# A kernel of a recurrent layer and a feed-forward layer: the second normalisation in two whole-chunk operations with a bf16 scale, where sixteen slice-wise ones in fp32 stood

## The chip, the cores and the metric

The kernel runs on the eight cores of one Trainium2 chip, one sequence of 4096 tokens on each, with no traffic between the cores. The metric is the device time of the slowest core, in microseconds (us). Each core has TensorE (PE: matmuls, with PEld for its weight loads), VectorE (DVE), ScalarE (ACT), GpSimd (POOL) and SyncE (SP). In this kernel POOL and SP issue DMAs and compute nothing. A granted clock of 1.00 in the profile is 2.4 GHz on TensorE, and 0.50 is 1.2 GHz.

## The reference, cut to what matters

x has 8 sequences of 4096 tokens of width 1024. Two layers follow each other; the change lies in the layer norm ahead of the second.

```python
# layer 1, on ln(x): RMS norm, gated projection, three 2048x2048 products, a scan over time
xn = z * rsqrt(mean(z*z) + 1e-6) * norm_w          # z = layernorm(x)
u  = (xn @ in_w.T + in_b) * sigmoid(xn @ gate_w.T + gate_b)
b, c, d = u @ b_w.T + b_b, u @ c_w.T + c_b, u @ d_w.T + d_b
hs = scan(h = a*h + b_t)
x  = x + z + (c*hs + d) @ out_w.T + out_b
# layer 2: layer norm and a gated feed-forward
xn2 = (x - mean(x)) / sqrt(var(x) + 1e-5)
x   = x + (silu(xn2 @ wg.T) * (xn2 @ wu.T)) @ wd.T # wg, wu, wd: int32 / 127
```

## The kernel before, in words

Everything is stored transposed: features lie on the 128 partitions, tokens along the free axis. Each core takes its 4096 tokens in 8 chunks of L = 512. The width of 1024 is DK = 8 slices of 128 features, so an activation is a tile [128, 8, 512]. A chunk goes through four stages:

1. The gated projection (`s_xn` into `s_uy`), 256 matmuls of 128x128 by 128x512.
2. The b, c and d products and the scan, 768 matmuls.
3. The output projection (L492 to L520), 128 matmuls, which writes `s_x1`, the stream after layer 1, slice by slice. As each slice comes, ScalarE makes a bf16 copy and its square, and TensorE sums both over the features by a matmul with a matrix of ones. After the last, `ln_chain` (L285) turns the sums into a mean (`M2`) and a reciprocal deviation (`R2`), both [128, 512] in `s_stt` and the same on every partition: four VectorE operations, then Ln and Exp on ScalarE. Meanwhile TensorE runs 16 matmuls whose result nobody reads (L528).
4. The feed-forward. First VectorE normalises: for each slice f it subtracts the mean (L545, into one of two fp32 buffers `s_sr`) and multiplies by `R2` (L547, into the bf16 tile `s_xn2`). Then come 384 matmuls for gate and up (L556 on) and 192 for down. The first gate product, jh = 0, is accumulated over k = 0 to 7; its matmul k waits for slice k of `s_xn2` alone (L562). All later matmuls need no further wait on `s_xn2`.

The order on each engine is the order in which the program emits; `Em.emit` adds the waits, and on VectorE and ScalarE each operation also waits for the one before it on that engine. Matmuls all go through the helper `mm` (L278 in the profile), so a matmul is told by its tiles. The profile leaves out the numbers in tile names: `s_x1` and `s_x2` read as `s_x`, and `s_xn2` as `s_xn`. The weights pass through slots of `s_wa`. A slot's next load is issued when TensorE has used the slot, from POOL (L238: wout, wfg, wfu, wfd) or SP (wb, wc, wd, wug). In the first chunk all weights come as fp32 or int32 (L233) and each is written back to memory as bf16 (L224), from where later chunks read them. While the feed-forward runs, VectorE and TensorE also prepare the next chunk's first normalisation (`FB_SCHED`).

Of the kernel before, what the change touches and what calls it, by code (L numbers as in the profile page):

```python
# [7 lines left out]
BF16 = mybir.dt.bfloat16  # L8
I32 = mybir.dt.int32
AF = mybir.ActivationFunctionType  # L10
# [3 lines left out]
P = 128  # L14
# [3 lines left out]
DK = DM // P  # L18
IK = INNER // P
HK = HID // P  # L20
L = 512
# [117 lines left out]
def build_nc(n_chunks=8):  # L139
    toks = n_chunks * L  # L140
    nc = bass.Bass("TRN2", target_bir_lowering=False)
# [14 lines left out]
    with contextlib.ExitStack() as ctx:  # L156
        e = ctx.enter_context
# [9 lines left out]
        s_x1 = e(nc.sbuf_tensor("s_x1", [P, DK, L], F32))  # L167
        s_x2 = e(nc.sbuf_tensor("s_x2", [P, DK, L], F32))
        s_xn = e(nc.sbuf_tensor("s_xn", [P, DK, L], BF16))
        s_xn2 = e(nc.sbuf_tensor("s_xn2", [P, DK, L], BF16))  # L170
        s_stt = e(nc.sbuf_tensor("s_stt", [P, 7, L], F32))
        s_sr = e(nc.sbuf_tensor("s_sr", [P, 2, L], F32))
        s_uy = e(nc.sbuf_tensor("s_uy", [P, 2 * IK * L], BF16))
        s_bsb = e(nc.sbuf_tensor("s_bsb", [P, 2, L], F32))
        s_hs = e(nc.sbuf_tensor("s_hs", [P, 2, L], F32))
# [12 lines left out]
        M1, R1, RMS1, M2, R2, T0c, Vc = range(7)  # L188

        em = Em()  # L190
# [15 lines left out]
        def slot_used(role, seq, tok):  # L206
            occ.setdefault(slot_of(role, seq), {}).setdefault(role, []).append(tok)
# [34 lines left out]
        def flush_wb(roles):  # L242
# [16 lines left out]
            waits=[tok_bias], inc="S")  # L259
# [5 lines left out]
        xn2_war = [None]  # L265
        x2_war = [None] * DK
        scr_war = [None]
        r_war = [None, None]
# [12 lines left out]
                b.w = tok  # L281
            return tok

        def ln_chain(b_sum, b_sq, mc, rc_col, rms_col, ln):
            m_ = s_stt[:, mc]  # L285
            t0 = s_stt[:, T0c]
            v_ = s_stt[:, Vc]
            tok_m = em.emit("V", (lambda m_=m_, b=b_sum: lambda v: v.tensor_scalar(
                m_, pbank[b][:], 1.0 / DM, None, ALU.mult))(),
                waits=[banks[b_sum].w, scr_war[0]], inc="V")  # L290
            banks[b_sum].r = tok_m
            tok_t0 = em.emit("V", (lambda t0=t0, b=b_sq: lambda v: v.tensor_scalar(
                t0, pbank[b][:], 1.0 / DM, None, ALU.mult))(),
                waits=[banks[b_sq].w], inc="V")
            banks[b_sq].r = tok_t0
            em.emit("V", (lambda v_=v_, m_=m_: lambda v: v.scalar_tensor_tensor(
                v_, m_, -1.0, m_, ALU.mult, ALU.mult))())
            tok_vp = em.emit("V", (lambda v_=v_, t0=t0: lambda v: v.scalar_tensor_tensor(
                v_, t0, EPS_LN, v_, ALU.add, ALU.add))(), inc="V")
            em.emit("S", (lambda t0=t0, v_=v_: lambda s: s.activation(  # L300
                t0, v_, AF.Ln))(), waits=[tok_vp])
            tok_r = em.emit("S", (lambda rc_col=rc_col, t0=t0: lambda s: s.activation(  # L302
                s_stt[:, rc_col], t0, AF.Exp, scale=-0.5))(),
                waits=[r_war[ln]], inc="S")
            tok_rms = None
            if rms_col is not None:
                tok_rc = em.emit("S", (lambda v_=v_, t0=t0: lambda s: s.activation(
                    v_, t0, AF.Exp, scale=-1.0))(), inc="S")
                tok_q = em.emit("V", (lambda v_=v_: lambda v: v.tensor_scalar(
                    v_, v_, -EPS_LN, 1.0 + EPS_RMS, ALU.mult, ALU.add))(),  # L310
                    waits=[tok_rc], inc="V")
                em.emit("S", (lambda t0=t0, v_=v_: lambda s: s.activation(
                    t0, v_, AF.Ln))(), waits=[tok_q])
                tok_rms = em.emit("S", (lambda rms_col=rms_col, t0=t0: lambda s: s.activation(
                    s_stt[:, rms_col], t0, AF.Exp, scale=-0.5))(), inc="S")
            scr_war[0] = tok_rms if tok_rms is not None else tok_r
            return tok_m, tok_r, tok_rms
# [78 lines left out]
        for c in range(n_chunks):  # L396
# [6 lines left out]
            for jg in range(IK):  # L403
                gg, off = jg // 2, 128 * (jg % 2)
                bu, bg = jg % 2, 2 + jg % 2
                for k in range(DK):
                    mm(bu, wug_in[:, gg % 2, k, off:off + 128], s_xn[:, k, :],
                       k == 0, k == DK - 1,
                       waits=([tok_wug_i[gg], tok_xn[k]] if jg == 0 else
                              ([tok_wug_i[gg]] if k == 0 else [])),  # L410
                       inc=(k == DK - 1))
                slot_used("wug_in", gg, banks[bu].w)
                for k in range(DK):
                    mm(bg, wug_g[:, gg % 2, k, off:off + 128], s_xn[:, k, :],
                       k == 0, k == DK - 1,
                       waits=[tok_wug_g[gg]] if k == 0 else [],
                       inc=(k == DK - 1))
                slot_used("wug_g", gg, banks[bg].w)
                if jg % 2 == 1 and gg + 2 < DK:
# [6 lines left out]
                    waits=[banks[bg].w, gsb_war[jg % 2]], inc="S")  # L426
# [3 lines left out]
                    waits=[banks[bu].w, tok_sig], inc="V")  # L430
# [11 lines left out]
            for j in range(IK):  # L442
                bb_, bc_, bd_ = j % 2, 2 + j % 2, 4 + j % 2
                for k in range(IK):
                    mm(bb_, wview("wb", j, IK)[:, k, :], u_v[:, k, :], k == 0, k == IK - 1,
                       waits=[tok_wb[j], tok_u[-1]] if k == 0 else [], inc=(k == IK - 1))
# [4 lines left out]
                    waits=[banks[bb_].w, tok_scan[j - 2] if j >= 2 else None], inc="S")  # L451
# [3 lines left out]
                    waits=[tok_bsb, tok_a], inc="V")  # L455
                em.emit("V", (lambda j=j: lambda v: v.tensor_copy(
                    s_h[:, j:j + 1], s_hs[:, j % 2, L - 1:L]))())
                for k in range(IK):
                    mm(bc_, wview("wc", j, IK)[:, k, :], u_v[:, k, :], k == 0, k == IK - 1,
                       waits=[tok_wc[j]] if k == 0 else [], inc=(k == IK - 1))  # L460
# [4 lines left out]
                    waits=[banks[bc_].w, tok_yv[j - 2] if j >= 2 else None], inc="S")  # L465
                for k in range(IK):
                    mm(bd_, wview("wd", j, IK)[:, k, :], u_v[:, k, :], k == 0, k == IK - 1,
                       waits=[tok_wd[j]] if k == 0 else [], inc=(k == IK - 1))
# [6 lines left out]
                elif j == IK - 2:  # L475
# [4 lines left out]
                    waits=[tok_csb], inc="V")  # L480
# [3 lines left out]
                    waits=[banks[bd_].w], inc="V")  # L484
# [7 lines left out]
            for j in range(DK):  # L492
# [10 lines left out]
                if j + 4 < DK:  # L503
# [4 lines left out]
                    waits=[banks[bo].w, tok_ob], inc="V")  # L508
                tok_cp2[j] = em.emit("S", (lambda j=j: lambda s: s.activation(  # L509
                    ua0[:, j], s_x1[:, j], AF.Identity))(),  # L510
                    waits=[tok_x1[j]], inc="S")
# [3 lines left out]
                if j >= 1:  # L515
                    mm(2, s_ones[:], ua0[:, j - 1], j - 1 == 0, j - 1 == DK - 1,
                       waits=[tok_cp2[j - 1]], inc=True)
                if j >= 2:
                    mm(3, s_ones[:], ua1[:, j - 2], j - 2 == 0, j - 2 == DK - 1,
                       waits=[tok_sq2[j - 2]], inc=True)  # L520
            mm(2, s_ones[:], ua0[:, DK - 1], False, True,
               waits=[tok_cp2[DK - 1]], inc=True)
            for j in (DK - 2, DK - 1):
                mm(3, s_ones[:], ua1[:, j], False, j == DK - 1,
                   waits=[tok_sq2[j]], inc=True)
            tok_m2, tok_r2, _ = ln_chain(2, 3, M2, R2, None, 1)
            dtok = None
            for i in range(16):  # L528
                dtok = em.emit("T", (lambda i=i: lambda t: t.matmul(
# [2 lines left out]
                    waits=[banks[6].r] if i == 0 else [],  # L532
                    inc="T" if i == 15 else None)
            xn_war[0] = dtok
            tok_wfg, tok_wfu = {}, {}
# [3 lines left out]
            tok_wfd = {}  # L539
            for j in range(2):  # L540
                tok_wfd[j] = load_w("wfd", j, j, c)
            tok_xn2 = [None] * DK
            for f in range(DK):
                sl = f % 2
                em.emit("V", (lambda f=f, sl=sl: lambda v: v.tensor_sub(  # L545
                    s_sr[:, sl], s_x1[:, f], s_stt[:, M2]))(), waits=[tok_m2])
                tok_xn2[f] = em.emit("V", (lambda f=f, sl=sl: lambda v: v.tensor_mul(  # L547
                    s_xn2[:, f], s_sr[:, sl], s_stt[:, R2]))(),
                    waits=[tok_r2, xn2_war[0]], inc="V")
            r_war[1] = tok_xn2[-1]  # L550

            if c == 0:
                flush_wb({"wug_in", "wug_g", "wb", "wc", "wd", "wout"})
# [2 lines left out]
            for jh in range(HK):  # L556
                gh, off = jh // 2, 128 * (jh % 2)
                bg_, bu_ = jh % 2, 2 + jh % 2
                for k in range(DK):
                    mm(bg_, wfg_v[:, gh % 2, k, off:off + 128], s_xn2[:, k, :],  # L560
                       k == 0, k == DK - 1,
                       waits=([tok_wfg[gh], tok_xn2[k]] if jh == 0 else  # L562
                              ([tok_wfg[gh]] if k == 0 else [])),
                       inc=(k == DK - 1))
                slot_used("wfg", gh, banks[bg_].w)
                for k in range(DK):
                    mm(bu_, wfu_v[:, gh % 2, k, off:off + 128], s_xn2[:, k, :],
                       k == 0, k == DK - 1,
                       waits=[tok_wfu[gh]] if k == 0 else [],
                       inc=(k == DK - 1))  # L570
                slot_used("wfu", gh, banks[bu_].w)
                if jh % 2 == 1 and gh + 2 < 12:
                    g2 = gh + 2
                    tok_wfg[g2] = load_w("wfg", g2, g2, c)
                    tok_wfu[g2] = load_w("wfu", g2, g2, c)
                if st_next is not None and jh == 12:
                    emit_stats1_mms(st_next)
                tok_silu = em.emit("S", (lambda jh=jh, bg_=bg_: lambda s: s.activation(  # L578
                    s_gsb[:, jh % 2], pbank[bg_][:], AF.Silu, scale=FFS))(),
                    waits=[banks[bg_].w, sg_war[jh % 2]], inc="S")  # L580
                tok_h[jh] = em.emit("V", (lambda jh=jh, bu_=bu_: lambda v: v.scalar_tensor_tensor(  # L581
                    hf_v[:, jh, :], pbank[bu_][:], 1.0, s_gsb[:, jh % 2],
                    ALU.mult, ALU.mult))(),
                    waits=[banks[bu_].w, tok_silu], inc="V")
                banks[bg_].r = tok_h[jh]
                banks[bu_].r = tok_h[jh]
                sg_war[jh % 2] = tok_h[jh]
                if st_next is not None and 14 <= jh < 14 + DK:
                    emit_sq1(st_next, jh - 14)
# [9 lines left out]
            for j in range(DK):  # L599
# [13 lines left out]
                if j + 2 < DK:  # L613
# [4 lines left out]
                    waits=[banks[bo].w, x2_war[j]], inc="V")  # L618
# [3 lines left out]
                    waits=[tok_x2[j]])  # L622
# [100 lines left out]
```

How the kernel before makes its waits and increments, by code:

```python
    def replay(self, stream, eng, semh):  # L106
        for fn, waits, tok, amt in self.streams[stream]:
            for sem, val in waits:
                eng.wait_ge(semh[sem], val)
            inst = fn(eng) if fn is not None else None
            if tok is not None:
                inst.then_inc(semh[tok[0]], amt)
```

## Time and profile before

| | us |
|---|---|
| median of 3 runs (lowest, highest) | 3510.84 (3507.16, 3513.09) |
| the profiled execution | 3511.13 |
| its span, slowest of 8 cores (core 4) | 3509.4 |
| its cores | 3486.3 to 3509.4 |
| TensorE busy | 3148.9 (90%) |
| VectorE busy | 1062.1 (30%) |
| ScalarE busy | 537.0 (15%) |

All rows are of core 4, the slowest. The span runs from the first to the last instruction on the core. A busy TensorE is not TensorE at its peak: at half clock a matmul takes twice as long and counts as busy for all of it. "Idle before" is the time an engine stood still just ahead of an instruction, with what ended the wait. The mean granted clock over the span is 0.970.

### The profile page before, as it was taken

What the parts mean: (1) busy time and instruction counts of PE and PEld (TensorE: products, weight loads), DVE (VectorE), ACT (ScalarE), POOL (GpSimd) and SP (SyncE); (2) the same over time, 40 slices, a digit from 0 to 9 for tenths busy, and PEclk for the clock granted to TensorE, in tenths of its full rate; (3) what the DMA queues carried; (4) which work ended last, traced back from release to release, by engine and by line L of the source; (5) the groups of instructions that cost most, each with busy time, mean ns of one, the idle gap of its engine ahead of it and who ended that gap; (6) DMA issues with size and microseconds to landing.
All of it is one profiled execution on the core that took longest, in us unless ns stands there. A gap on an engine that the chain in (4) does not pass through costs nothing.

```text
span 3509.4 us, 39434 instructions; the slowest of 8 cores (3486.3 to 3509.4 us)
## 1 busy us (share of the span) xinstructions
PE 3148.9 (90%) x13924; PEld 1394.5 (40%) x14208; DVE 1062.1 (30%) x1546; ACT 537.0 (15%) x794; POOL 204.6 (6%) x388
## 2 busy tenths in 40 slices
PE   2787776899899999999899998999999998999989
PEld 0333332344344444444344443444444443444434
DVE  3222314222342222422333223422224223332231
ACT  0111210111211121111211112111211112111120
POOL 0011010000100001000010001000010000100010
PEclk9999998999999999999999999999999999999999
DMA  5899997543445433554245434464334542444333
GB/s 108 187 219 221 224 220 176 186 152 126 133 146 194 154 123 124 175 174 152 96 150 195 153 114 132 144 204 151 126 121 170 178 150 102 145 166 158 115 128 129
DMA packets 153840, 545.81 MB, mean 156 GB/s; under 512 B 17456, under 2 KB 17456, under 8 KB 153648
## 3 DMA queue, kind: packets, MB, share of 16 engines
q1 hardware_dynamic: 98352, 325.16, 27.1%
q0 software_dynamic: 55296, 218.13, 24.4%
q8 instruction: 116, 1.90, 0.2%
q14 instruction: 76, 0.62, 0.1%
HBM read 526.44 MB, written 73.40 MB: 171 GB/s over the span
## 4 chain that ended last, share of the span: by engine, by line
PE 71%; DMA 16%; DVE 9%; issue 2%; ACT 1%; DVEq 0%; SPq 0%; another core or an unknown queue 0%; ACTq 0%; POOLq 0%; POOL 0%
PE pb L278 71%; DMA s_wa<-dw_wd 3%; DMA s_wa<-cw_wug_in 2%; DMA cw_wd<-s_wa 2%; DMA s_wa<-dw_wfu 2%; DMA cw_wfu<-s_wa 1%; DVE s_xn L358 1%; DVE s_xn L547 1%; DVE s_sr L354 1%; DVE s_sr L356 1%; DVE s_w L367 1%; DMA s_x<-x 1%; DVE s_sr L545 1%; DMA s_wa<-dw_wug_g 1%; DMA cw_wfd<-s_wa 1%
## 5 line engine op out<-in xcount | busy, mean ns | idle before, releaser
L278 PE MATMUL pb<-s_uy,s_wa 128*128 128x512 bf16 x8531 | 1903.7, 381 | 126.7 <-DVE s_x L615 25.6
L278 PE MATMUL pb<-s_xn,s_wa 128*128 128x512 bf16 x5017 | 1165.5, 390 | 178.0 <-DVE s_xn L547 81.6
L278 PEld LDWEIGHTS pb<-s_uy,s_wa 128*128 128x128 bf16 x8704 | 849.2, 98 | 1171.6 <-issue 170.7
L278 PEld LDWEIGHTS pb<-s_xn,s_wa 128*128 128x128 bf16 x5120 | 508.6, 100 | 832.3 <-issue 264.9
L581 DVE SCALAR_TENSOR_TENSOR s_uy<-pb,s_gsb 128x512 bf16<-128x512 f32 x192 | 132.7, 691 | 560.6 <-PE pb L278 542.3
L452 DVE TENSOR_TENSOR_SCAN s_hs<-s_a,s_h,s_bsb 128x512 f32<-128x512 f32 x128 | 164.3, 1284 | 442.7 <-ACT s_bsb L448 441.5
L427 DVE SCALAR_TENSOR_TENSOR s_uy<-pb,s_bias,s_gsb 128x512 bf16<-128x512 f32 x128 | 96.1, 751 | 404.5 <-ACT s_gsb L423 399.0
L448 ACT ACTIVATE s_bsb<-pb,s_bias 128x512 f32<-128x512 f32 x128 | 88.0, 688 | 815.6 <-PE pb L278 790.7
L578 ACT ACTIVATE s_gsb<-pb 128x512 f32<-128x512 f32 x192 | 114.7, 597 | 577.0 <-PE pb L278 549.6
L481 DVE SCALAR_TENSOR_TENSOR s_uy<-pb,s_bias,s_yv 128x512 bf16<-128x512 f32 x128 | 96.2, 751 | 267.7 <-PE pb L278 254.5
L478 DVE TENSOR_TENSOR s_yv<-s_csb,s_hs 128x512 f32<-128x512 f32 x128 | 88.6, 692 | 251.6 <-ACT s_csb L462 251.6
L423 ACT ACTIVATE s_gsb<-pb,s_bias 128x512 f32<-128x512 f32 x128 | 88.0, 687 | 373.0 <-PE pb L278 358.6
L462 ACT ACTIVATE s_csb<-pb,s_bias 128x512 f32<-128x512 f32 x128 | 88.0, 687 | 364.9 <-PE pb L278 351.1
L238 POOL DMA_DIRECT2D s_wa<-cw_wout x56 | 29.6, 530 | 1769.4 <-PE pb L278 1768.7
L505 DVE SCALAR_TENSOR_TENSOR s_x<-pb,s_ob,s_w 128x512 f32<-128x512 f32 x64 | 48.1, 751 | 197.6 <-PE pb L278 194.9
L615 DVE SCALAR_TENSOR_TENSOR s_x<-pb,s_x 128x512 f32<-128x512 f32 x64 | 44.2, 691 | 142.3 <-PE pb L278 135.5
L238 POOL DMA_DIRECT2D s_wa<-cw_wfg x84 | 44.5, 530 | 566.2 <-PE pb L278 526.0
L278 PE MATMUL pb<-s_xbf,s_ones 128*128 128x512 bf16 x125 | 36.1, 411 | 40.7 <-DVE s_xbf L328 40.5
L509 ACT ACTIVATE s_uy<-s_x 128x512 bf16<-128x512 f32 x64 | 40.3, 629 | 199.6 <-DVE s_x L505 199.6
L423 ACT ACT_TABLE_LOAD x8 | 10.3, 1283 | 324.3 <-PE pb L278 324.3
L547 DVE TENSOR_TENSOR s_xn<-s_sr,s_stt 128x512 bf16<-128x512 f32 x64 | 44.3, 692 | 22.3 <-ACT s_stt L302 16.5
L358 DVE SCALAR_TENSOR_TENSOR s_xn<-s_sr,s_nw,s_stt 128x512 bf16<-128x512 f32 x64 | 48.1, 751 | 7.4 <-DVE s_sr L356 1.5
(44 smaller groups left out, 643.3 us busy)
## 6 DMA issues: line engine op xcount, KB each, us to landing
s_wa<-cw_wb SPq DMA_DIRECT2D x112, 512.0 KB, 3.3
s_wa<-cw_wc SPq DMA_DIRECT2D x112, 512.0 KB, 3.3
s_wa<-cw_wd SPq DMA_DIRECT2D x112, 512.0 KB, 3.3
s_wa<-cw_wfg POOLq DMA_DIRECT2D x84, 512.0 KB, 3.8
s_wa<-cw_wfu POOLq DMA_DIRECT2D x84, 512.0 KB, 4.8
s_wa<-cw_wfd POOLq DMA_DIRECT2D x56, 768.0 KB, 5.3
s_wa<-cw_wug_in SPq DMA_DIRECT2D x56, 512.0 KB, 4.1
s_wa<-cw_wug_g SPq DMA_DIRECT2D x56, 512.0 KB, 4.6
```

Of the source, the lines that this page charges most:

```text
L278: lambda t: t.matmul(pbank[bi][:], lh, rh, start=st, stop=sp))(),
L358: tok = em.emit("V", (lambda f=f, sl=sl: lambda v: v.scalar_tensor_tensor(s_xn[:, f], s_sr[:, sl], s_nw[:, f:f + 1], s_stt[:, RMS1], ALU.m ...
L423: tok_sig = em.emit("S", (lambda jg=jg, bg=bg: lambda s: s.activation(s_gsb[:, jg % 2], pbank[bg][:], AF.Sigmoid, bias=s_bias[:, 16 + jg:1 ...
L427: tok_u[jg] = em.emit("V", (lambda jg=jg, bu=bu: lambda v: v.scalar_tensor_tensor(u_v[:, jg, :], pbank[bu][:], s_bias[:, jg:jg + 1], s_gsb ...
L448: tok_bsb = em.emit("S", (lambda j=j, bb_=bb_: lambda s: s.activation(s_bsb[:, j % 2], pbank[bb_][:], AF.Identity, bias=s_bias[:, 32 + j:3 ...
L452: tok_scan[j] = em.emit("V", (lambda j=j: lambda v: v.tensor_tensor_scan(s_hs[:, j % 2], s_a[:, j:j + 1].broadcast_to((P, L)), s_bsb[:, j ...
L462: tok_csb = em.emit("S", (lambda j=j, bc_=bc_: lambda s: s.activation(s_csb[:, j % 2], pbank[bc_][:], AF.Identity, bias=s_bias[:, 48 + j:4 ...
L478: tok_yv[j] = em.emit("V", (lambda j=j: lambda v: v.tensor_mul(s_yv[:, j % 2], s_csb[:, j % 2], s_hs[:, j % 2]))(), waits=[tok_csb], inc="V")
L481: tok_y[j] = em.emit("V", (lambda j=j, bd_=bd_: lambda v: v.scalar_tensor_tensor(y_v[:, j, :], pbank[bd_][:], s_bias[:, 64 + j:65 + j], s_ ...
L547: tok_xn2[f] = em.emit("V", (lambda f=f, sl=sl: lambda v: v.tensor_mul(s_xn2[:, f], s_sr[:, sl], s_stt[:, R2]))(), waits=[tok_r2, xn2_war[ ...
L578: tok_silu = em.emit("S", (lambda jh=jh, bg_=bg_: lambda s: s.activation(s_gsb[:, jh % 2], pbank[bg_][:], AF.Silu, scale=FFS))(), waits=[b ...
L581: tok_h[jh] = em.emit("V", (lambda jh=jh, bu_=bu_: lambda v: v.scalar_tensor_tensor(hf_v[:, jh, :], pbank[bu_][:], 1.0, s_gsb[:, jh % 2], ...
```

## The change

`ln_chain` gets an optional place for the reciprocal deviation. For the second normalisation this is a new bf16 tile `s_r2b` [128, 512], so that ScalarE's Exp writes bf16 there and not fp32 into `s_stt`. The eight subtractions become one over the whole [128, 8, 512] tile, with the mean repeated along the slices, and it writes bf16 straight into `s_xn2`. The eight multiplications become one, in place on `s_xn2`, with both inputs and the output in bf16. The first gate matmul waits for that one operation. The difference is rounded to bf16 before it is multiplied.

```diff
+        s_r2b = e(nc.sbuf_tensor("s_r2b", [P, L], BF16))
...
-        def ln_chain(b_sum, b_sq, mc, rc_col, rms_col, ln):
+        def ln_chain(b_sum, b_sq, mc, rc_col, rms_col, ln, rc_out=None):
...
-            tok_r = em.emit("S", (lambda rc_col=rc_col, t0=t0: lambda s: s.activation(
-                s_stt[:, rc_col], t0, AF.Exp, scale=-0.5))(),
+            rdst = s_stt[:, rc_col] if rc_out is None else rc_out
+            tok_r = em.emit("S", (lambda rdst=rdst, t0=t0: lambda s: s.activation(
+                rdst, t0, AF.Exp, scale=-0.5))(),
                 waits=[r_war[ln]], inc="S")
...
-            tok_m2, tok_r2, _ = ln_chain(2, 3, M2, R2, None, 1)
+            tok_m2, tok_r2, _ = ln_chain(2, 3, M2, R2, None, 1, rc_out=s_r2b[:])
...
-            tok_xn2 = [None] * DK
-            for f in range(DK):
-                sl = f % 2
-                em.emit("V", (lambda f=f, sl=sl: lambda v: v.tensor_sub(
-                    s_sr[:, sl], s_x1[:, f], s_stt[:, M2]))(), waits=[tok_m2])
-                tok_xn2[f] = em.emit("V", (lambda f=f, sl=sl: lambda v: v.tensor_mul(
-                    s_xn2[:, f], s_sr[:, sl], s_stt[:, R2]))(),
-                    waits=[tok_r2, xn2_war[0]], inc="V")
-            r_war[1] = tok_xn2[-1]
+            m2_b = s_stt[:, M2:M2 + 1].broadcast_to((P, DK, L))
+            r2_b = s_r2b[:].rearrange("p (o t) -> p o t", o=1).broadcast_to((P, DK, L))
+            em.emit("V", (lambda m2_b=m2_b: lambda v: v.tensor_sub(
+                s_xn2[:], s_x1[:], m2_b))(), waits=[tok_m2, xn2_war[0]])
+            tok_xn2w = em.emit("V", (lambda r2_b=r2_b: lambda v: v.tensor_mul(
+                s_xn2[:], s_xn2[:], r2_b))(), waits=[tok_r2], inc="V")
+            r_war[1] = tok_xn2w
...
-                       waits=([tok_wfg[gh], tok_xn2[k]] if jh == 0 else
+                       waits=([tok_wfg[gh], tok_xn2w] if jh == 0 and k == 0 else
```

VectorE in the first chunk, from the last operation of `ln_chain` to the feed-forward, before. S is ScalarE's semaphore, V VectorE's own, T TensorE's.

```order
L298 SCALAR_TENSOR_TENSOR s_stt<-s_stt 128x512 [waits V]
L545 TENSOR_TENSOR s_sr<-s_x,s_stt 128x512 [waits V]
L547 TENSOR_TENSOR s_xn<-s_sr,s_stt 128x512 [waits V,S]
L545 TENSOR_TENSOR s_sr<-s_x,s_stt 128x512 [waits V]
L547 TENSOR_TENSOR s_xn<-s_sr,s_stt 128x512 [waits V]
...
L545 TENSOR_TENSOR s_sr<-s_x,s_stt 128x512 [waits V]
L547 TENSOR_TENSOR s_xn<-s_sr,s_stt 128x512 [waits V]
L581 SCALAR_TENSOR_TENSOR s_uy<-pb,s_gsb 128x512 [waits V,T,S] x15
```

The same place now:

```order
L297 SCALAR_TENSOR_TENSOR s_stt<-s_stt 128x512 [waits V]
L299 SCALAR_TENSOR_TENSOR s_stt<-s_stt 128x512 [waits V]
L546 TENSOR_TENSOR s_xn<-s_x,s_stt 128x4096 [waits V]
L548 TENSOR_TENSOR s_xn<-s_xn,s_r2b 128x4096 [waits V,S]
L581 SCALAR_TENSOR_TENSOR s_uy<-pb,s_gsb 128x512 [waits V,T,S] x15
```

Sixteen operations on 512 elements a partition have become two on 4096; the wait for ScalarE's reciprocal stood after the first eighth of the subtractions and stands after all of them.

TensorE at the start of the same feed-forward, before. G0 and G1 are the semaphores of the DMAs that load the first gate and up weights.

```order
L529 MATMUL pb<-s_xn,s_ones 128x512 x16
L278 MATMUL pb<-s_xn,s_wa 128x512 [waits G0,V]
L278 MATMUL pb<-s_xn,s_wa 128x512 [waits V] x7
L278 MATMUL pb<-s_xn,s_wa 128x512 [waits G1]
L278 MATMUL pb<-s_xn,s_wa 128x512 x23
```

And now:

```order
L531 MATMUL pb<-s_xn,s_ones 128x512 x16
L279 MATMUL pb<-s_xn,s_wa 128x512 [waits G0,V]
L279 MATMUL pb<-s_xn,s_wa 128x512 x7
L279 MATMUL pb<-s_xn,s_wa 128x512 [waits G1]
L279 MATMUL pb<-s_xn,s_wa 128x512 x23
```

The seven matmuls behind the first have lost their own waits on VectorE. No instruction has moved on TensorE, ScalarE, POOL or SP.

## Rows read from the trace of the kernel before

**Rows 1.** The page: the span, and the busy time of TensorE (PE).
```profile
span 3509.4 us, 39434 instructions; the slowest of 8 cores (3486.3 to 3509.4 us)
...
PE 3148.9 (90%) x13924; PEld 1394.5 (40%) x14208; DVE 1062.1 (30%) x1546; ACT 537.0 (15%) x794; POOL 204.6 (6%) x388
```

**Rows 2.** Waits, whole span: engine, line, releaser: us in total, times, longest.
```profile
PE pb L278 <- DVE s_xn L547: 81.6, 64, 3.0
...
PE pb L278 <- DVE s_x L615: 25.6, 12, 3.2
```

**Rows 3.** Timeline, last chunk: start us, us, engine, line, operation [idle before <-releaser].
```profile
3357.52 3.61 PE L529 MATMUL pb<-s_xn,s_ones 128*128 128x512 bf16 x16
...
3360.34 0.69 DVE L545 TENSOR_TENSOR s_sr<-s_x,s_stt 128x512 f32<-128x512 f32 x1
...
3362.33 0.63 ACT L302 ACTIVATE s_stt<-s_stt 128x512 f32<-128x512 f32 x1
3363.06 0.69 DVE L547 TENSOR_TENSOR s_xn<-s_sr,s_stt 128x512 bf16<-128x512 f32 x1 [2.03 <-ACT s_stt L302]
...
3363.90 0.58 PE L278 MATMUL pb<-s_xn,s_wa 128*128 128x512 bf16 x1 [2.76 <-DVE s_xn L547]
...
3374.20 0.69 DVE L547 TENSOR_TENSOR s_xn<-s_sr,s_stt 128x512 bf16<-128x512 f32 x1
...
3375.04 3.57 PE L278 MATMUL pb<-s_xn,s_wa 128*128 128x512 bf16 x8 [1.00 <-DVE s_xn L547]
...
3375.84 0.15 PEld L278 LDWEIGHTS pb<-s_xn,s_wa 128*128 128x128 bf16 x1 [0.28 <-issue]
3376.27 0.15 PEld L278 LDWEIGHTS pb<-s_xn,s_wa 128*128 128x128 bf16 x1 [0.28 <-issue]
```

**Rows 4.** Groups by line and shape: count | busy us, mean ns | idle before.
```profile
L452 DVE TENSOR_TENSOR_SCAN s_hs<-s_a,s_h,s_bsb 128x512 f32<-128x512 f32 x128 | 164.3, 1284 | 442.7 <-ACT s_bsb L448 441.5 <-DVE s_xbf L328 1.2
...
L545 DVE TENSOR_TENSOR s_sr<-s_x,s_stt 128x512 f32<-128x512 f32 x64 | 44.3, 692 | 7.4 <-DVE s_xn L547 0.9
...
L339 DVE TENSOR_TENSOR s_xbf<-s_xbf 128x512 bf16<-128x512 bf16 x64 | 27.2, 426 | 7.9 <-PE pb L278 1.2 <-DVE s_uy L581 0.9 <-DVE s_xbf L328 0.2
```

**Rows 5.** Timeline of ScalarE in the b/c/d stage of a middle chunk.
```profile
836.37 0.69 ACT L462 ACTIVATE s_csb<-pb,s_bias 128x512 f32<-128x512 f32 x1 [2.77 <-PE pb L278]
...
846.73 0.69 ACT L462 ACTIVATE s_csb<-pb,s_bias 128x512 f32<-128x512 f32 x1 [2.77 <-PE pb L278]
```

**Rows 6.** Windows, last chunk: us, busy (x) by engine, PEclk, DMA share, GB/s.
```profile
core 4: us, PE busy (x) PEld busy (x) DVE busy (x) ACT busy (x) POOL busy (x), PEclk, DMA share, GB/s
3364.00:3368.00 4.00, 1.65 (x3) 0.21 (x2) 3.48 (x6) 0.00 (x0) 0.00 (x0) 0.50 0.03 12
...
3381.00:3385.00 4.00, 4.00 (x20) 1.79 (x19) 0.69 (x1) 0.60 (x1) 1.06 (x2) 1.00 0.36 122
```

**Rows 7.** The same columns in the chunk before it.
```profile
2965.20:2967.90 2.70, 2.70 (x7) 1.08 (x8) 0.00 (x0) 1.88 (x2) 0.00 (x0) 0.51 0.00 0
2967.90:2971.00 3.10, 3.10 (x16) 1.37 (x14) 0.69 (x1) 0.58 (x1) 0.13 (x1) 1.00 0.00 0
```

**Rows 8.** The same columns around the start of the second chunk.
```profile
640.00:648.70 8.70, 0.00 (x0) 0.00 (x0) 0.00 (x0) 0.00 (x0) 0.00 (x0) 0.50 1.02 304
648.70:653.60 4.90, 4.86 (x12) 1.81 (x13) 0.00 (x0) 0.00 (x0) 0.00 (x0) 0.50 0.56 227
653.60:657.00 3.40, 3.40 (x17) 1.50 (x16) 0.75 (x1) 0.69 (x1) 0.00 (x0) 0.99 0.02 5
```

**Rows 9.** The same columns in the feed-forward stage of the first chunk.
```profile
421.00:425.00 4.00, 1.38 (x3) 0.21 (x2) 3.48 (x6) 0.00 (x0) 0.00 (x0) 0.50 1.07 222
...
439.00:449.00 10.00, 3.55 (x16) 1.44 (x15) 1.38 (x2) 0.60 (x1) 2.11 (x4) 0.82 1.00 228
449.00:560.00 111.00, 92.07 (x377) 38.63 (x384) 20.97 (x34) 15.12 (x24) 9.00 (x17) 0.92 0.92 210
```

**Rows 10.** Timeline of TensorE at the start of a middle chunk.
```profile
1063.48 36.89 PE L278 MATMUL pb<-s_xn,s_wa 128*128 128x512 bf16 x160 [3.14 <-DMA s_wa<-cw_wug_in]
```

## The prediction

> **What bounds the kernel now.** I read the page first. TensorE is busy for 3148.9 of 3509.4 us, 90% [rows 1]; VectorE, the engine that the change relieves, is not the bound on average. So VectorE matters only where TensorE waits for it. The waits of the whole span say where: TensorE stood still 81.6 us in 64 waits for L547, the multiplication of the second normalisation, and no other releaser costs it more; the down projection's L615, for one, has 25.6 us [rows 2]. 64 is 8 chunks of 8 slices, the loop that the change rewrites. 10.2 us a chunk is 0.29% of the time, 81.6 us is 2.3%.
>
> The timeline of the last chunk shows the wait from inside [rows 3]. The sixteen unread matmuls end at 3361.13 (3357.52 + 3.61). VectorE starts the first subtraction at 3360.34, waits 2.03 us for ScalarE's Exp (L302, ends 3362.96), starts the first multiplication at 3363.06 and the eighth at 3374.20. Those are 14 operations apart, so one takes 11.14/14 = 0.796 us: 0.692 busy [rows 4] and 0.10 between two. TensorE receives one slice every 1.59 us, does a matmul with it and waits again; only at 3375.04, with the eighth, does it run on. From the first subtraction to that matmul: 3375.04 - 3360.34 = **14.70 us**.
>
> The windows add the clock. Through this sparse stretch it is 0.50 [rows 6], the lower level of 1.2 GHz, and it stays there for a while after the work is dense: in the last chunk the weight loads still come 0.43 us apart at 3376 [rows 3], and at 3381 to 3385 it is 1.00 [rows 6]. One chunk earlier the low clock lasts 2.7 us from the start of the dense work [rows 7].
>
> **What is added, removed and moved.** No instruction moves on TensorE, ScalarE or either DMA queue; only VectorE's sixteen operations become two, and seven waits of matmuls go.
>
> *The subtraction.* It reads and writes as now (one operand and the mean in fp32), on eight times the elements. Rows 4 have two operations of this kind on 512 elements: all fp32 inputs 692 ns, all bf16 426 ns. The difference, 266 ns, is what halving the ticks saves, so 512 ticks are 532 ns and the fixed part is 160 ns. For 4096 elements: 160 + 8 x 532 = 4416 ns. It starts where the first subtraction starts (+0), since its inputs are the same, and ends at +4.42. The reciprocal is there at +2.62 (3362.96 - 3360.34), so the 2.03 us wait for ScalarE vanishes behind the subtraction. What is late next is VectorE itself.
>
> *The multiplication.* It starts at +4.42 + 0.10 = +4.52. All three tensors are bf16, as in the 426 ns row. If it runs at that rate: 160 + 4 x 532 = 2288 ns, end at +6.81. If it runs at the fp32 row's rate: 4416 ns, end at +8.94. No row has an operand repeated over slices, so these are the two ends; the nearest row is the bf16 one and I take 2.29. VectorE's work falls by 16 x 0.69 - 6.70 = 4.4 us a chunk, which is worth nothing by itself.
>
> The Trainium skill (Vector Engine (DVE) Microarchitecture Reference, section 5.1 on performance modes) grants two elements a cycle to a two-source operation when every tensor has 2-byte elements and unit step in the innermost dimension, and asks nothing of the outer one. By that rule a slice repeated along the outer dimension keeps the doubled rate, 2.29 us; no run here has shown it yet.
>
> *TensorE.* From the end of a multiplication to the matmul is 3375.04 - 3374.89 = 0.15 us [rows 3]. The first matmul now starts at +6.96. It no longer has seven done when it starts running on: those seven, hidden behind VectorE before, now stand in line. Their price at full clock is 10.36 us for 48 matmuls (two evacuations of c one j apart, which is 3 x 16 matmuls) [rows 5], 0.216 each, 1.51 in all.
>
> *The clock.* The idle stretch ahead of the first matmul grows from 2.76 to 3367.30 - 3361.13 = 6.2 us. That would cost if the clock were high today, but it is 0.50 across the stage already. What counts is how long it stays low once the matmuls are dense, now from +6.96 and before from +14.70. After an idle stretch of over 8.7 us with no matmul at all, at the second chunk's start, it was low for 4.9 us of dense work and then 0.99 [rows 8]. In the last chunk it is at most 3381 - 3375.04 = 6.0, one chunk earlier 2.7 [rows 6, 7]. So a full pause brings no longer tail than the sparse matmuls do. I take the same tail in both kernels. A microsecond of tail costs half a microsecond, so tails 3.3 us apart move a chunk by 1.65 either way; over seven chunks much of this averages out.
>
> The Trainium skill (TensorE: Matmul & The Clock Gate, the section on why this matters for your kernels) says to keep idle gaps between bursts of matmuls short, or the clock halves. Read against this change it forbids gathering eight waits into one. The row says the clock is halved with the gaps spread out too, so the rule is already broken and changes nothing in the sum.
>
> *Sum for a chunk:* 14.70 - 6.96 - 1.51 = **6.23 us**.
>
> *How many chunks pay.* In seven of eight, DMA has nothing to say here: its share is 0.03 at 3364 to 3368 [rows 6], so the weights are in. The gain should stay, since loads, evacuations and the next chunk's preparation are all released by TensorE's progress. At the next chunk's start TensorE waits 3.14 us for a wug_in load [rows 10]; that load hangs on slots which TensorE frees and moves with it. In the first chunk the DMA engines are full, 1.07 beside the normalisation, 1.00 and 0.92 behind it [rows 9]: weights come in four bytes and are written back. An earlier TensorE will wait for them sooner. The bounds are 0 and 6.2 us; I take 0, the row of a full DMA.
>
> Total 7 x 6.23 = 43.6 us. From the profiled execution's 3511.1 that is 3467.5; it stands 0.3 above the median of the runs, 3510.8, so I say **3467 us**, 1.2% faster.
>
> **Rivals.**
>
> *The multiplication stays at one element a cycle* (the change doesn't do all it says). For it: no row with a repeated bf16 operand. Against: the bf16 row. Costs 4.42 - 2.29 = 2.13 us a chunk, 7 x 4.10 = 28.7 us gained: 3482.
>
> *More than I count.* The first chunk pays too (6.2), or the clock survives the pause, since it falls only some time after TensorE goes quiet; for that, the low tail is saved, about half of 4.4 us, 15 us over seven chunks. Against the second: at 6.2 us the pause is longer than today's 2.76, and the low clock covers today's already. 3461 with the first alone, 3452 with the second alone.
>
> *The gain is given back to a transfer.* TensorE reaches the end of the feed-forward 6 us earlier and waits there for wug_in [rows 10] or for the down weights. For it: that wait exists. Against: it is 3.14 us, and the loads are issued by TensorE's own progress. If all is lost, 3505 to 3511; I name 3508.
>
> *Slower: the long operations run at the rate of the scan.* The one VectorE operation here with a repeated operand beside two others is the scan, L452: 1284 ns for 512 elements [rows 4], 160 fixed and 1124 for the ticks. If repeating an operand cost that rate, one long operation takes 160 + 8 x 1124 = 9152 ns, two 18.3, the first matmul starts at +18.55, and with 1.51 it is 20.06 against 14.70: 5.4 us lost a chunk, 7 x 5.4 = 37.5, 3549. It becomes a loss once the two take more than 14.70 - 0.25 - 1.51 = 12.94 us together (6.70 forecast). Against it: a scan feeds each result into the next element, which neither of these does.
>
> **How the numbers follow.** Forecast 76%; multiplication at single rate 11%; more than counted 6%; given back 4%; scan's rate 3%. A measurement of this kernel can tell about 0.2%, 7 us, from no change: faster is 76 + 11 + 6 = 93%, within it the "given back" 4%, slower 3%. The forecast's own range comes from the tails (a mean of 0.8 us a chunk either way is 6 us), the first chunk (6 down) and the run's own spread: 3457 to 3476. To leave out no more than two in ten it must reach the single-rate case: 3456 to 3484.
>
> **What would show it.** Right: in each chunk one subtraction near 4.42 us and one multiplication near 2.29 with no wait for ScalarE between; TensorE's wait for VectorE ahead of the feed-forward 8 times near 6.2 us, about 49 us in all where 81.6 stood; matmuls running on from the first; low clock for 3 to 6 us behind it; chunks 1 to 7 shorter by about 6 us, and the first one's gain eaten by longer DMA waits. Wrong: a multiplication of 4.4 us; a low clock of 7 us or more after the matmuls start; TensorE's waits for wug_in or wfd grown in the later chunks by what the normalisation gave.

## The result and the profile after

| | before | after |
|---|---|---|
| median | 3510.8 us | 3469.5 us |
| the profiled execution | 3511.1 | 3470.4 |
| its span, slowest core | 3509.4 | 3468.5 |
| the mean over its eight cores | 3498.7 | 3460.5 |

The ratio is 0.9888, with a 95% interval of 0.9871 to 0.9905: the change makes the kernel 1.1% faster, and 3467 was forecast. (Ratios here and below leave out executions in which the cores of a die ran at a lower clock.)

The page of the changed kernel (its slowest core is core 2) answers to [rows 1]:

```profile
span 3468.5 us, 39154 instructions; the slowest of 8 cores (3448.4 to 3468.5 us)
...
PE 3128.1 (90%) x13924; PEld 1392.0 (40%) x14208; DVE 1027.0 (30%) x1434; ACT 536.8 (15%) x794; POOL 203.8 (6%) x388
```

VectorE has 112 instructions fewer, 14 for each of 8 chunks, and 35 us less work: 4.4 a chunk. TensorE's waits, against [rows 2]:

```profile
PE pb L279 <- DVE s_xn L548: 50.5, 8, 6.6
...
PE pb L279 <- DMA s_wa<-cw_wug_in: 20.1, 6, 12.2
PE pb L279 <- DMA s_wa<-dw_wfg: 18.3, 3, 16.2
PE pb L279 <- DMA s_wa<-dw_wfu: 17.3, 8, 3.8
PE pb L279 <- DMA s_wa<-dw_wfd: 16.8, 3, 6.9
```

The same rows before, for the four loads:

```profile
PE pb L278 <- DMA s_wa<-dw_wfd: 24.8, 4, 8.3
PE pb L278 <- DMA s_wa<-cw_wug_in: 21.1, 6, 12.4
...
PE pb L278 <- DMA s_wa<-dw_wfg: 12.9, 5, 6.7
...
PE pb L278 <- DMA s_wa<-dw_wfu: 10.9, 6, 3.4
```

Eight waits for the multiplication in place of 64, 6.3 us each. The wait for wug_in is no longer than before. The dw rows belong to the first chunk, more on them below. The groups of VectorE's two long operations:

```profile
L546 DVE TENSOR_TENSOR s_xn<-s_x,s_stt 128x4096 bf16<-128x4096 f32 x8 | 35.4, 4425 | 0.8
L548 DVE TENSOR_TENSOR s_xn<-s_xn,s_r2b 128x4096 bf16<-128x4096 bf16 x8 | 18.3, 2292 | 1.4 <-DVE s_xn L546 1.4
```

And the timeline of the last chunk, against [rows 3]:

```profile
3325.50 3.61 PE L531 MATMUL pb<-s_xn,s_ones 128*128 128x512 bf16 x16
...
3328.32 4.42 DVE L546 TENSOR_TENSOR s_xn<-s_x,s_stt 128x4096 bf16<-128x4096 f32 x1
...
3330.31 0.63 ACT L304 ACTIVATE s_r2b<-s_stt 128x512 bf16<-128x512 f32 x1
3332.92 2.29 DVE L548 TENSOR_TENSOR s_xn<-s_xn,s_r2b 128x4096 bf16<-128x4096 bf16 x1 [0.17 <-DVE s_xn L546]
...
3335.36 6.93 PE L279 MATMUL pb<-s_xn,s_wa 128*128 128x512 bf16 x23 [6.24 <-DVE s_xn L548]
```

Forecast from the subtraction's start: reciprocal at +2.62, multiplication at +4.52, first matmul at +6.96. Found: +2.62, +4.60, +7.04. ScalarE is done long before the subtraction is; TensorE stands still in one piece and then runs on. The clock behind it, against [rows 6]:

```profile
core 2: us, PE busy (x) PEld busy (x) DVE busy (x) ACT busy (x) POOL busy (x), PEclk, DMA share, GB/s
3330.00:3335.00 5.00, 0.00 (x0) 0.00 (x0) 4.83 (x2) 0.85 (x2) 0.00 (x0) 0.68 0.31 128
3335.00:3338.60 3.60, 3.24 (x8) 1.20 (x9) 0.21 (x1) 0.00 (x0) 0.00 (x0) 0.50 0.02 7
3338.60:3342.00 3.40, 3.35 (x16) 1.56 (x16) 0.69 (x1) 1.88 (x2) 0.00 (x0) 1.00 0.00 0
```

It falls during the pause and is full again 3.2 us after the first matmul. Over the 56 starts of a feed-forward from the second chunk on (seven on each core), the stretch of dense matmuls at half clock is 2.7 to 6.0 us long, 4.0 in the mean; before it was 2.7 to 6.0, 4.6 in the mean.

**Where the time went**, cut at the weight load of the first unread matmul (L529 before, L531 after), which stands just ahead of the change in each chunk; this is the chunk's mark. Means over the eight cores of one profiled execution each:

| us | start to chunk 1's mark | chunk 1's to 2's | each step, chunks 2 to 8 | chunk 8's mark to the end | span |
|---|---|---|---|---|---|
| before | 406.8 | 480.0 | 410.27 | 150.3 | 3498.7 |
| after | 409.8 | 482.7 | 404.02 | 143.9 | 3460.5 |
| difference | +3.0 | +2.7 | -6.25 (six of them) | -6.4 | -38.2 |

The seven later chunks give 6 x 6.25 + 6.4 = 43.9 us, where 43.6 were forecast. The first, with the start, is 5.7 us longer; what that is worth comes with the reasons, below.

A shorter stretch tells the gain more sharply. From the start of the first unread matmul to the fourth product of gate and up that VectorE takes from TensorE (L581), the mean over the 56 places of chunks 2 to 8 is 32.50 us before and 26.03 after: 6.47 less, with a spread (standard deviation) of half a microsecond from place to place, where single steps spread by 1.4 to 1.5.

### The profile page after: what moved, and what is told of

It is laid out like the page before. It is cut to its first block, busy times and chain, and to the rows that moved or that the text cites. A ratio compares the mean times of both kernels' runs of the same rounds, so it can differ in the third digit from the quotient of the medians.

```text
span 3468.5 us, 39154 instructions; the slowest of 8 cores (3448.4 to 3468.5 us)
## 1 busy us (share of the span) xinstructions
PE 3128.1 (90%) x13924; PEld 1392.0 (40%) x14208; DVE 1027.0 (30%) x1434; ACT 536.8 (15%) x794; POOL 203.8 (6%) x388
## 4 chain that ended last, share of the span: by engine, by line
PE 73%; DMA 16%; DVE 7%; issue 2%; ACT 1%; SPq 0%; DVEq 0%; another core or an unknown queue 0%; POOLq 0%; ACTq 0%; POOL 0%
PE pb L279 73%; DMA s_wa<-dw_wd 3%; DMA s_wa<-dw_wfu 2%; DMA cw_wfu<-s_wa 2%; DMA s_wa<-cw_wug_in 2%; DMA cw_wd<-s_wa 2%; DVE s_xn L360 1%; DMA cw_wug_in<-s_wa 1%; DMA s_x<-x 1%; DVE s_sr L356 1%; DVE s_sr L358 1%; DVE s_w L369 1%; DVE s_xn L546 1%; DMA s_wa<-dw_wfd 1%; DMA s_wa<-dw_wout 1%
## 5 line engine op out<-in xcount | busy, mean ns | idle before, releaser
L279 PE MATMUL pb<-s_xn,s_wa 128*128 128x512 bf16 x5017 | 1143.9, 387 | 158.6 <-DVE s_xn L548 50.5
L581 DVE SCALAR_TENSOR_TENSOR s_uy<-pb,s_gsb 128x512 bf16<-128x512 f32 x192 | 132.8, 692 | 583.4 <-PE pb L279 536.7
L239 POOL DMA_DIRECT2D s_wa<-cw_wfu x84 | 44.3, 528 | 88.8 <-PE pb L279 80.0
```

The source lines that it names most:

```text
L239: unit=unit: lambda g: g.dma_start(dst, cw[role][unit]))(),
L279: lambda t: t.matmul(pbank[bi][:], lh, rh, start=st, stop=sp))(),
```

## The experiments

The parts of the eight variants, in the same cut, with the ratio of the times to the kernel before. The column "to the fourth product" is the short stretch just named (mean of the 56 places; before 32.50, after 26.03). The code lines shown are cut, and are set against the changed kernel where nothing else is said.

| kernel | chunk 1's to 2's | each step | to the fourth product | last mark to the end | ratio, 95% interval |
|---|---|---|---|---|---|
| e1, scale in fp32 | 478.8 | 406.04 | 28.37 | 146.4 | 0.9915 (0.9900 to 0.9931) |
| e2, sixteen operations, bf16 | 478.6 | 408.18 | 30.35 | 149.0 | 0.9958 (0.9944 to 0.9972) |
| e4, subtraction twice | 476.4 | 408.88 | 31.01 | 149.1 | 0.9978 (0.9968 to 0.9989) |
| e5, 1 unread matmul | 478.6 | 403.67 | 25.88 | 143.8 | 0.9875 (0.9857 to 0.9894) |
| e3, multiplication in pairs | 478.6 | 403.20 | 24.70 | 142.5 | 0.9861 (0.9839 to 0.9883) |
| e6, 44 unread | 477.8 | 401.57 | 24.05 | 141.8 | 0.9851 (0.9801 to 0.9901) |
| e8, pairs and 37 unread | 478.0 | 401.35 | 23.50 | 142.3 | 0.9825 (0.9798 to 0.9852) |
| e9, subtraction in bf16 too | 477.1 | 399.43 | 21.67 | 142.9 | 0.9788 (0.9763 to 0.9813) |

The step is a sharper measure than the ratio (e5's rests on two executions): it is a mean over 48 chunks, and nothing of the first chunk or the start is in it. The stretch to the fourth product is sharper still. What follows it hardly differs: from the last (24th) such product to the next mark, the ten kernels take 306.7 to 307.7 us. In e9's last part, cores 0 and 1 ended at a granted clock of 0.81 and took some 14 us longer; the other six have 139.3.

**e1: how much is the bf16 scale?**

```diff
-tok_m2, tok_r2, _ = ln_chain(2, 3, M2, R2, None, 1, rc_out=s_r2b[:])
+tok_m2, tok_r2, _ = ln_chain(2, 3, M2, R2, None, 1)
...
-r2_b = s_r2b[:].rearrange("p (o t) -> p o t", o=1).broadcast_to((P, DK, L))
+r2_b = s_stt[:, R2:R2 + 1].broadcast_to((P, DK, L))
```

> The changed kernel with the reciprocal deviation left in fp32, so that the whole-chunk multiplication has one fp32 input; nothing else differs. What it tells: the worth of the bf16 scale alone. The theory (a two-input operation takes the doubled rate only when all its tensors are bf16): the multiplication takes 4.42 us where it took 2.29, TensorE's wait ahead of the feed-forward grows by 2.13 us, and a chunk from the second on takes 404.0 + 2.1 = 406.1 us. Seven chunks: 3469 + 15 = 3484 us. Rival (the gain is all in having two operations in place of sixteen, and the bf16 output is enough): the multiplication stays near 2.3 us and the time at 3469.

```profile
L548 DVE TENSOR_TENSOR s_xn<-s_xn,s_stt 128x4096 bf16<-128x4096 bf16 x8 | 35.4, 4426 | 1.4 <-DVE s_xn L546 1.4
```

The theory held: 4426 ns against 2292, for 2.13 us, and a step longer by 2.02 (2.34 to the fourth product; the low clock is 0.4 longer in the mean there, worth 0.2). (The row gives the type of one input; the other, `s_stt`, is fp32.) One fp32 input of two takes the doubled rate away. The Trainium skill's rule that every tensor must have 2-byte elements (Vector Engine (DVE) Microarchitecture Reference, section 5.1) is borne out from both sides by these rows, the mixed one here and the repeated bf16 operand above.

**e2: the bf16 multiplication without the merging**

Against the kernel before, the subtraction and the multiplication of slice f (`ln_chain` writes `s_r2b`, as in the changed kernel):

```diff
-                    s_sr[:, sl], s_x1[:, f], s_stt[:, M2]))(), waits=[tok_m2])
+                    s_xn2[:, f], s_x1[:, f], s_stt[:, M2]))(), waits=[tok_m2, xn2_war[0]])
...
-                    s_xn2[:, f], s_sr[:, sl], s_stt[:, R2]))(),
-                    waits=[tok_r2, xn2_war[0]], inc="V")
+                    s_xn2[:, f], s_xn2[:, f], s_r2b[:]))(),
+                    waits=[tok_r2], inc="V")
```

> The kernel before with its sixteen slice-wise operations kept, and only the multiplications in bf16 (bf16 difference in place, bf16 scale). The theory: a multiplication takes 0.43 us and not 0.69, so that a slice comes every 0.69 + 0.43 + 0.20 = 1.32 us and not 1.59; the eighth comes 8 x 0.27 = 2.1 us earlier. A chunk takes 410.3 - 2.1 = 408.2 us, the whole 3511 - 15 = 3496 us. Together with e1 it splits the change's 6.2 us a chunk. Rival (bf16 alone gives most of the gain, since TensorE starts on the first slice): 404 to 405 us a chunk and about 3470.

```profile
L547 DVE TENSOR_TENSOR s_xn<-s_x,s_stt 128x512 bf16<-128x512 f32 x64 | 44.3, 692 | 7.4 <-DVE s_xn L549 0.9
...
L549 DVE TENSOR_TENSOR s_xn<-s_xn,s_r2b 128x512 bf16<-128x512 bf16 x64 | 27.2, 425 | 22.3 <-ACT s_r2b L304 16.5
```

408.18 where 408.2 was expected. So of the change's 6.25 us a chunk, bf16 in the slices alone gives 2.1 and the merging alone (e1) 4.2, and together they make the whole. ScalarE's wait (16.5 us over 8 chunks) stays in e2 and is gone in the merged kernels.

**e4: is VectorE's time paid in full, and does a longer pause cost clock?**

```diff
+em.emit("V", (lambda m2_b=m2_b: lambda v: v.tensor_sub(
+    s_xn2[:], s_x1[:], m2_b))())
```

> The changed kernel with its whole-chunk subtraction done twice over, which alters nothing in the result and adds 4.42 + 0.11 = 4.53 us of VectorE work ahead of the multiplication. It asks two things. First, is VectorE's time here worth its full length in each chunk: the theory says yes from the second chunk on (404.0 + 4.5 = 408.5 us) and nothing in the first, whose transfers are the bound: 3469 + 7 x 4.53 = 3501 us. If the first pays too, 3505. Second, does a longer pause of TensorE (10.8 us where it was 6.2) bring a longer stretch at half clock behind it: the theory says no. The rival, that the stretch grows with the pause, adds up to 3.4 us of low clock, 1.7 us of time a chunk: 410.2 us a chunk and 3513.

TensorE's wait, then VectorE's three operations in a late chunk, then the pause and what follows it, in the same columns as above:

```profile
PE pb L279 <- DVE s_xn L550: 86.9, 8, 11.1
```

```profile
2940.42 4.43 DVE L546 TENSOR_TENSOR s_xn<-s_x,s_stt 128x4096 bf16<-128x4096 f32 x1
2944.95 4.42 DVE L548 TENSOR_TENSOR s_xn<-s_x,s_stt 128x4096 bf16<-128x4096 f32 x1
2949.55 2.29 DVE L550 TENSOR_TENSOR s_xn<-s_xn,s_r2b 128x4096 bf16<-128x4096 bf16 x1 [0.17 <-DVE s_xn L548]
```

```profile
2941.30:2952.00 10.70, 0.01 (x1) 0.05 (x2) 10.26 (x3) 1.64 (x3) 0.00 (x0) 0.61 0.25 104
2952.00:2954.00 2.00, 2.00 (x5) 0.68 (x6) 0.00 (x0) 0.00 (x0) 0.00 (x0) 0.50 0.00 0
2954.00:2957.00 3.00, 3.00 (x8) 1.03 (x7) 0.00 (x0) 1.35 (x2) 0.00 (x0) 0.50 0.00 0
2957.00:2960.00 3.00, 3.00 (x14) 1.32 (x13) 0.69 (x1) 0.53 (x1) 0.00 (x0) 0.94 0.00 0
```

The step grew by 4.86 us for 4.53 us of work; the rival wanted 6.2. The low stretch is again 2.7 to 6.0 us, in the mean 4.8 against 4.0, which is worth 0.4 of step: 4.53 + 0.4 = 4.93, and to the fourth product it is 4.98. So a pause of 10.8 us brings the same range of low stretches as one of 6.2, though not the same mean. The first chunk, with TensorE's longest pause and 4.53 us more work than in the changed kernel, has the shortest step of all, 476.4. And the whole came out at 3500.5 us (the median), where 3501 was expected if the first chunk does not pay for the added work and 3505 if it does.

**e5: fewer unread matmuls**

```diff
-for i in range(16):
+for i in range(1):
```

> The changed kernel with one unread matmul in place of sixteen between the sums and the feed-forward. TensorE's pause grows from 6.2 us to about 9.5 us, while the first gate matmul starts at the same time. The theory: the clock falls earlier in the pause, where nobody notices, and comes back as long after the dense work begins as now (3 to 6 us): no change, 404.0 us a chunk and 3469 us, plus or minus 4. The rival (the sixteen still do their work and shorten the low stretch): the low stretch grows, by up to 3.4 us, 1.7 us of time a chunk, 3482 us.

The pause:

```profile
2916.70:2926.20 9.50, 0.02 (x2) 0.05 (x2) 8.80 (x5) 2.55 (x3) 0.00 (x0) 0.68 0.58 237
2926.20:2929.00 2.80, 2.80 (x7) 0.97 (x8) 0.00 (x0) 0.00 (x0) 0.00 (x0) 0.50 0.00 0
```

No loss: 403.67 against 404.02, 25.88 against 26.03, a mean low stretch of 3.7 us against 4.0. Sixteen unread matmuls, which end 6.2 us before the next work, buy nothing.

**e6: enough unread matmuls to fill the pause**, `range(44)` in the same place.

> The changed kernel with 44 unread matmuls in place of 16: 44 x 0.216 = 9.5 us, which fills the pause to within 0.4 us of the first gate matmul. The theory: in the changed kernel 2.7 to 6.0 us of dense work behind the pause run at half clock (4.0 in the mean over 56 chunk starts), which costs half of that; with the pause filled the clock never falls there, and a chunk takes 404.0 - 2.0 = 402.0 us, 3469 - 15 = 3454 us. Rival (the low stretch does not come from the pause but from the layer's change of work, or the unread matmuls end late): 404 us a chunk or more, 3469 us or more.

A late chunk, from the start of the unread matmuls to past the start of the gate's:

```profile
2905.56 9.66 PE L531 MATMUL pb<-s_xn,s_ones 128*128 128x512 bf16 x44
...
2915.42 44.84 PE L279 MATMUL pb<-s_xn,s_wa 128*128 128x512 bf16 x207 [0.20 <-DVE s_xn L548]
```

```profile
2905.00:2915.40 10.40, 10.09 (x46) 4.35 (x46) 9.49 (x6) 2.74 (x4) 0.52 (x1) 1.00 0.63 247
2915.40:2920.00 4.60, 4.58 (x22) 2.12 (x23) 0.62 (x1) 1.88 (x2) 0.00 (x0) 1.00 0.01 4
```

The clock is 1.00 across the place, and at none of the 56 starts is there a low stretch. To the fourth product the gain is 1.98 us, and half of the 4.0 us of low clock is 2.0; the step falls by 2.45. The ratio's interval is wide, and overlaps that of the changed kernel; the verdict rests on the stretch, the step and the clock. The low clock was thus a cost in both kernels, the one that the forecast rightly left out of their difference.

**e3: the multiplication in four pieces**

```diff
+NS = 2
...
+for f in range(0, DK, NS):
+    tok_xn2w = em.emit("V", (lambda r2_b=r2_b, f=f: lambda v: v.tensor_mul(
+        s_xn2[:, f:f + NS], s_xn2[:, f:f + NS], r2_b))(), waits=[tok_r2], inc="V")
...
-                       waits=([tok_wfg[gh], tok_xn2w] if jh == 0 and k == 0 else
+                       waits=([tok_wfg[gh], tok_xn2[k]] if jh == 0 else
```

> The changed kernel with its one multiplication cut into four over two slices each, and a gate matmul of jh = 0 waiting for its own pair. A piece takes 0.16 + 2 x 0.266 = 0.69 us and comes every 0.79. The first matmul starts 1.6 us earlier than in the changed kernel; at half clock two matmuls need 0.86 us, so TensorE runs on from there. The theory: 404.0 - 1.6 = 402.4 us a chunk, 3469 - 11 = 3458 us. Rival (three more operations on VectorE cost 3 x 0.27 us and the last slice decides): the last pair is there 0.7 us later than the changed kernel's whole tile but only two matmuls are left; at full clock the gain is 0.5 us a chunk, 3465 us.

```profile
PE pb L279 <- DVE s_xn L551: 37.1, 8, 4.6
```

TensorE's wait fell from 6.3 to 4.6 us a chunk, as the theory had it, and it waits once a chunk, not for each pair. But the step fell by 0.82 us only, nearer to the rival's 0.5 than to 1.6. The low stretch, from the first matmul on, is longer by 0.5 in the mean (4.6 against 4.0), worth 0.26, and 1.6 - 0.26 is what the stretch to the fourth product shows: 26.03 - 24.70 = 1.33. So the theory holds where the edit acts. The missing half microsecond lies behind the 24th product, where this execution took 307.72 us and the changed kernel's 307.16; short falls of the clock there cost it 1.99 us against 1.60, which is 0.4 of it. e5 and e6 too lie 0.35 and 0.45 from what was expected, so I take half a microsecond for what a step of one profiled execution can tell.

**e8 and e9: together**

```diff
+tok_mb[0] = em.emit("S", lambda s: s.activation(
+    s_m2b[:], m_, AF.Identity), waits=[tok_m, r_war[ln]], inc="S")
...
-    s_xn2[:], s_x1[:], m2_b))(), waits=[tok_m2, xn2_war[0]])
+    s_xn2[:], ua0, m2_b))(), waits=[tok_mb[0], tok_cp2[DK - 1], xn2_war[0]])
```

(The first two lines are in `ln_chain`; `m2_b` repeats `s_m2b`, a bf16 copy of the mean, and `ua0` is the bf16 copy of the stream. These lines are e9's, which has the pairs and 29 unread matmuls beside them; e8 has only the pairs and 37 unread matmuls.)

> The multiplication in four pieces and 37 unread matmuls (8.0 us, to within 0.3 us of the first gate matmul, now at 8.3). The theory: the clock stays at its full level, a pair comes every 0.79 us and takes 0.43, so the last matmul of the first group starts 0.5 us before that of the kernel with 44: 401.5 us a chunk, 3451 us. Rival (TensorE working little over half of the time in that stretch lets the clock fall all the same): the low stretch is back, 402.4 us a chunk as with the pairs alone, 3458 us.

> As the kernel with pairs, but the subtraction too runs on bf16 alone: it reads the bf16 copy of the stream that the sums already use and a bf16 copy of the mean, which ScalarE writes while VectorE computes the variance. 29 unread matmuls. The subtraction takes 2.29 us and not 4.42; then the reciprocal deviation, there 2.6 us after the subtraction's start, is the later one, and the first piece starts at 2.7 and not at 4.5. The theory: 1.8 us a chunk below the kernel with pairs and 37, 399.7 us a chunk, 3438 us. Rival (ScalarE's extra copy delays Ln and Exp by its 0.63 us): 1.2 us a chunk, 3443 us.

TensorE in a late chunk of e8, at the first pairs:

```profile
2911.94 0.59 PE L279 MATMUL pb<-s_xn,s_wa 128*128 128x512 bf16 x2
2912.73 0.59 PE L279 MATMUL pb<-s_xn,s_wa 128*128 128x512 bf16 x2 [0.20 <-DVE s_xn L551]
```

e9's timeline in a late chunk:

```profile
2889.53 2.29 DVE L553 TENSOR_TENSOR s_xn<-s_uy,s_m2b 128x4096 bf16<-128x4096 bf16 x1 [0.17 <-DVE s_stt L305]
...
2891.46 0.63 ACT L310 ACTIVATE s_r2b<-s_stt 128x512 bf16<-128x512 f32 x1
2892.19 3.08 DVE L557 TENSOR_TENSOR s_xn<-s_xn,s_r2b 128x1024 bf16<-128x1024 bf16 x4 [0.36 <-ACT s_r2b L310]
2893.03 0.59 PE L282 MATMUL pb<-s_xn,s_wa 128*128 128x512 bf16 x2
2894.04 0.38 PE L282 MATMUL pb<-s_xn,s_wa 128*128 128x512 bf16 x1 [0.42 <-DVE s_xn L557]
```

e8's clock did not fall at any of the 56 starts, though TensorE waits 0.2 us between its pairs there. Its step, 401.35, cannot be told from e6's 401.57, where 0.5 less was expected; to the fourth product it is 0.55 less. e9 took 1.92 us more off (1.83 to the fourth product), for 1.8 expected; now VectorE waits 0.36 us for ScalarE again, and that is the next limit. At 0.9788 it is faster than both kernels. Its price is rounding: the stream and the mean go into the difference as bf16.

## Why the prediction was right, and the term that was off

- **Where to look.** Right. The row of waits named the place, and the time came from there: 6.47 us a chunk by the fourth product behind it, and 6.46 by the twenty-fourth.
- **The subtraction, 4.42 us, and the multiplication, 2.29.** 4.425 and 2.292. Two rows of 512 elements gave both within 0.2%, by a fixed part and a part for each tick. The two rivals that hung on a repeated operand are out: it costs nothing, neither beside fp32 (the subtraction) nor beside bf16.
- **ScalarE's wait hidden.** Right: the reciprocal is there 1.8 us before the subtraction ends (+2.62 and +4.42).
- **First matmul at +6.96.** +7.04; the 0.08 is 0.17 between the long operations where 0.10 was taken. In e4 the second subtraction, which waits for VectorE alone, follows the first by 0.10, and the multiplication, which waits for ScalarE too, follows by 0.17: the difference goes with the wait for another engine, not with the length of the operation.
- **Seven matmuls to catch up, at full-clock price, and the same low tail.** Held: 6.25 a step for 6.23. That this is so close is part luck. The tail was 0.55 us shorter in the mean, worth 0.28, and the first matmul 0.08 late, so 6.43 would be due; the stretch to the fourth product has 6.47, and the step lost 0.2 of it elsewhere, within what one execution can tell. e4 and e5 show that the length of the pause does not set the tail. The Trainium skill's advice to keep the gaps short (TensorE: Matmul & The Clock Gate, the section on why this matters for your kernels) did not count against this change, as its clock was low on both sides; e6, at 1.98 us a chunk, shows that it is sound advice all the same, if the gap is filled to its end.
- **Gain kept to the end.** Right for chunks 2 to 8: the wait for wug_in is 20.1 us against 21.1, and the rival that gives the gain back to a transfer is out there.
- **The first chunk pays nothing: the term that was off.** The sum put it at 0, by the row of a full DMA, with bounds of 0 and 6.2 us of gain. In the profiled executions the start and the first chunk together came out 5.7 us longer (3.0 and 2.7), outside these bounds. That is why the mean over the cores fell by 38.2 us and not by 43.9, and the slowest core by 40.9. The mechanism is as forecast: TensorE does start earlier, and then stands. In the window that answers to the second of [rows 9] it does nothing at all for 10 us, with DMA at 0.97:

```profile
439.00:449.00 10.00, 0.00 (x0) 0.00 (x0) 0.00 (x0) 0.00 (x0) 2.00 (x4) 0.58 0.97 267
```

Its longest wait for dw_wfg is 16.2 us, and it waits 52.4 us for the three kinds of feed-forward weights where it was 48.6 (on another core). How much of the 5.7 us is the change's own? Little, as far as the runs tell. No experiment repeats it: with pauses shorter and longer, they have 405.0 to 407.4 us to the first mark and 476.4 to 478.8 behind it, where the two kernels have 406.8 and 480.0, 409.8 and 482.7. The profiled execution is also the longest of the nine that enter the ratio, by the mean over its cores: 3460.5, the nine together 3454.8. Nineteen executions of the kernel before, taken with the experiments, have 3496.1. Between these the gain is 41.3 us, so that some 2.6 are lost outside the seven chunks and not 5.7. What cost them stays open. The median, 3469.5, lies inside the stated 3457 to 3476.

## What to carry to other kernels

An engine that is 30% busy can still be worth 1% if the bound engine stands still for it once a chunk: read the waits, not the busy shares. A chain that feeds slices one by one looks like overlap, but if the feeder is slower than the consumer, only the time to the last slice counts; then fewer, longer operations and the doubled rate win, even though the first slice comes later. Work out what one long operation takes from two short ones of different rate. And a stage that is bound by transfers, here the first chunk, is to be left out of the count.

## What the hardware showed that I had not expected

The longest stretch at half clock did not grow with the pause ahead of it: with pauses of 6.2 us (after), 9.5 (e5) and 10.8 (e4) the longest stretch of dense work at 1.2 GHz was 6.0, 5.9 and 6.0 us, and with one-at-a-time matmuls (before) 6.0. The means, 4.0, 3.7 and 4.8 us, do not follow the pause either. Sixteen matmuls at the pause's start did nothing; 44, up to its end, removed the stretch at all 56 starts and took 2.0 us off a chunk by its fourth product, 2.45 off a step.
